# Two-round gather of the first chunk and an even spread of the later gathers in a three-layer cross network

**Profile.** One profiled execution on the slowest core, in us unless ns is written; L12 is line 12 of the kernel. 1 busy time (PEld: TensorE's weight loads), 2 busy tenths in 40 slices (PEclk: granted clock), 3 DMA queues, 4 the chain that ended last, 5 costly groups with the idle time before them and its releaser, 6 DMA issues.

```text
span 680.8 us, 11242 instructions
## 1 busy us (share of the span) xinstructions
PE 637.9 (94%) x2951; PEld 511.8 (75%) x2951; DVE 537.3 (79%) x1526; ACT 483.8 (71%) x1530; POOL 555.1 (82%) x538
## 2 busy tenths in 40 slices
PE   5539999999999999979999999999999999999977
PEld 5316878777778888867777888886777888887757
DVE  3937999998798888885789888888789888887550
ACT  3505888788888767657888767767888776767860
POOL 6878999999999999989789999996578666767550
PEclk9759999999999999997999999999999999999999
DMA  8297832055222321035312322025411221000000
GB/s 265 53 208 188 293 90 81 16 104 150 79 67 71 62 87 38 4 64 158 98 47 72 76 81 61 5 31 156 116 59 62 77 82 57 5 2 0 1 1 0
DMA packets 70930, 53.92 MB, mean 79 GB/s; under 512 B 55201, under 2 KB 57361, under 8 KB 70530
## 3 DMA queue, kind: packets, MB, share of 16 engines
q1 hardware_dynamic: 58482, 51.07, 26.1%
q0 software_dynamic: 4320, 1.11, 1.9%
q10 hardware_dynamic: 8064, 1.02, 1.0%
HBM read 49.90 MB, written 3.28 MB: 78 GB/s over the span
## 4 chain that ended last, share of the span: by engine, by line
POOL 46%; PE 39%; issue 5%; SPq 3%; ACT 3%; DMA 3%; DVE 1%; POOLq 0%; ACTq 0%; DVEq 0%
POOL scaled L439 17%; POOL e_next L413 16%; PE l_ps L851 9%; PE l_ps L853 9%; PE l_ps L852 9%; POOL scaled L441 6%; PE l_ps L864 4%; POOL scaled L443 3%; PE l_ps L872 3%; ACT scaled L520 2%; POOL xp L446 2%; POOL xd L453 2%; SPq L271 1%; PE l_ps L829 1%; PE l_ps L830 1%
## 5 line engine op out<-in xcount | busy, mean ns | idle before, releaser
L520 ACT ACTIVATE scaled<-l_ps,e_bd 128x128 f32<-128x128 f32 x1280 | 348.8, 385 | 98.4 <-PE l_ps L853 95.7
L730 DVE SCALAR_TENSOR_TENSOR xd<-l_ps,e_bd,xd 128x128 f32<-128x128 f32 x1152 | 332.0, 344 | 74.5 <-PE l_ps L853 69.6
L439 POOL TENSOR_TENSOR scaled<-scaled 128x512 f32<-128x512 f32 x192 | 244.0, 1295 | 58.3 <-ACT scaled L520 57.4
L851 PE MATMUL l_ps<-w1h,x1h 128*128 128x512 f32 (+1 forms) x640 | 281.1, 439 | 7.2 <-ACT scaled L520 5.5
L853 PE MATMUL l_ps<-w1h,x1l 128*128 128x512 f32 (+1 forms) x640 | 250.3, 391 | 0.0
L852 PE MATMUL l_ps<-w1l,x1h 128*128 128x512 f32 (+1 forms) x640 | 250.3, 391 | 0.0
L413 POOL DMA_INDIRECT e_next<-in_tbl,idx_all x135 | 134.3, 995 | 28.3 <-issue 16.0
L851 PEld LDWEIGHTS l_ps<-w1h,x1h 128*128 128x128 f32 x640 | 121.3, 190 | 45.4 <-ACT scaled L520 10.1
L853 PEld LDWEIGHTS l_ps<-w1h,x1l 128*128 128x128 f32 x640 | 120.8, 189 | 26.1
L852 PEld LDWEIGHTS l_ps<-w1l,x1h 128*128 128x128 f32 x640 | 121.6, 190 | 20.7
L441 POOL TENSOR_TENSOR scaled<-scaled 128x512 f32<-128x512 f32 x63 | 80.1, 1298 | 13.5 <-ACT scaled L520 13.2
(11 more groups left out here) (80 smaller groups left out, 410.8 us busy)
## 6 DMA issues: line engine op xcount, KB each, us to landing
shifted<-et_dram SPq DMA_DIRECT2D x48, 468.0 KB
base<-et_dram SPq DMA_DIRECT2D x16, 234.0 KB
base<-et_dram SPq DMA_DIRECT2D x92, 40.0 KB
shifted<-et_dram SPq DMA_DIRECT2D x92, 40.0 KB
gs<-in_f SPq DMA_DIRECT2D x1, 2496.0 KB, 15.2
w<-in_f SPq DMA_DIRECT2D x1, 2496.0 KB, 9.5
e_next<-in_tbl,idx_all POOLq DMA_INDIRECT x135
shifted<-et_dram SPq DMA_DIRECT2D x48, 44.0 KB
```

Of the source, the lines that this page charges most:

```text
L439: nc.gpsimd.tensor_tensor(s[step + 1], s[step], s[step + 1], ALU.add).then_inc(pool_added, 1)
L520: last = nc.scalar.activation(scaled[:, 2 * ja + tt, i * M:(i + 1) * M], l2_ps[:, 2 + tt, i * M:(i + 1) * M], ACT.Copy, scale=e[:, FOFF[j] ...
L730: nc.vector.scalar_tensor_tensor(out=acc, in0=y, scalar=e_col, in1=acc, op0=ALU.mult, op1=ALU.add).then_inc(fma_done, 1)
L851: nc.tensor.matmul(y, xh, w1h[:, rows], start=True, stop=False)
```

**Starting point.**

- median of 3 runs: 680.87 us
- profiled execution: 682.58 us, span 680.8 us, mean granted clock 0.975
- PE / PEld / DVE / ACT / POOL busy: 637.9 / 511.8 / 537.3 / 483.8 / 555.1 us
- chain that ended last: POOL 46%, PE 39%, issue 5%, SPq 3%, ACT 3%, DMA 3%
- first of the 18 gathers of chunk 0 on POOL (L413): starts at 3.27 us
- chunk 0 copied into `ep` (ACT, L542): starts at 31.89 us
- load of `e_bd` for chunk 0 issued: 37.41 us, landed 7.1 us later
- first product of layer 2 (PE, L851), first use of it (DVE, L726): 55.84 us, 56.89 us
- ACT waits for `base` of the next chunk: 0.2 us in 130 to 165, 5.7 us in 300 to 335, 2.5 us in 460 to 500

**Task.**

```python
e = jnp.stack([tbl_0[ids[:, 0]], ..., tbl_38[ids[:, 38]]], axis=1)   # 512 x 39 x 16
x0 = xk = e
for W in (f0, f1, f2):                     # (39*39, 128), (128*39, 128), (128*39, 128)
    z = jnp.einsum('bfd,bgd->bfgd', x0, xk).reshape(b, f * g, d)
    xk = jnp.einsum('bpd,pm->bmd', z, W)
    outs.append(xk)
z = jnp.sum(jnp.concatenate(outs, axis=1), axis=-1)                  # 512 x 384
h = jnp.maximum(jnp.concatenate([z, dense_ctx], axis=1) @ W_top1 + b_top1, 0.0)
h = jnp.maximum(h @ W_top2 + b_top2, 0.0)
y = h @ W_top3
```

**Modification.** Chunk 0's gathers of the large tables are split: rows 0 to 31 (group 0) of all 18 tables, then rows 32 to 127 of all 18, with indices from a tile of their own. Group 0's stores wait for the first round only; `keep_ep(0)`, and with it `e_bd`, waits for both. 10 gathers of chunk 1 (22 before) come ahead of the loop; the other 107 are dealt evenly over half groups 0 to 19. The small tables are cut as row mod 128 and row div 128, so the tables of 1250 rows have 10 candidates instead of 16, three tables to a round instead of two, and 7 rounds in all; the first rounds wait for the first table load alone. The low part of `w1` for fields 20 to 38 moves from GpSimd to VectorE, the sum `w0_s` behind the lookup. Of group 0's three `shifted` loads two go through ScalarE's queue (`load_part`, unchanged but for its `queue` argument). `keep_ep` of a later chunk moves from slot 28 to slot 31 of the chunk before.

```diff
-SMALL_K = {1000: 8, 1250: 16}
-W0_AFTER = 3
+SMALL_K = {1000: 8, 1250: 10}
+LO_SHIFT = 7
 W1_CUT = 20 * M
-EARLY = 22
+EARLY = 10
+GATHER_PHASES = 2 * GPC * (CHUNKS - 2) + 4
...
-EP_AT = 28
+EP_AT = 31
...
-    plan = {}
-    for c in range(1, CHUNKS):
-        todo = [(c, f) for f in range(F)]
-        if c == 1:
-            del todo[:EARLY]
-            phases = range(0, 5)
-        else:
-            first = 2 * GPC * (c - 2) + 5
-            phases = range(first, first + 2 * GPC)
-        n = -(-len(todo) // len(phases))
-        for i, x in enumerate(todo):
-            plan.setdefault((phases[i // n], i % n), []).append(x)
+    plan, per_phase = {}, collections.Counter()
+    todo = [(1, f) for f in range(EARLY, F)] + [(c, f) for c in range(2, CHUNKS) for f in range(F)]
+    for n, x in enumerate(todo):
+        phase = n * GATHER_PHASES // len(todo)
+        plan.setdefault((phase, per_phase[phase]), []).append(x)
+        per_phase[phase] += 1
     return plan
...
-            sp.wait_ge(gathered[0], gathers(0))
+            sp.wait_ge(gathered_first, 16 * len(others))
             sp.wait_ge(looked_kept, len(small))
             store_laps(sp, 0, 0)
             sp.wait_ge(eblk_zero, 1)
             load_base(0)
-            for h in range(len(PARTS)):
-                load_part(0, h)
+            load_part(sp, 0, 1)
             load_left(0)
-            load_part(1, 0)
-            load_part(1, 1)
+            load_part(sp, 1, 0)
+            load_part(sp, 1, 1)
             load_base(1)
-            load_part(1, 2)
+            load_part(sp, 1, 2)
             load_left(1)
...
-            def gather(c, f):
+            def gather(c, f, rows=slice(0, P)):
 
                 if c >= 2 and f == 0:
                     for n in range(GPC):
                         pool.wait_ge(et_stored[n], 32 * (c - 1))
                     pool.wait_ge(ep_ready, c - 1)
                 nc.gpsimd.indirect_dma_start(
-                    out=e_next[:, c % 2, f, :], out_offset=None, in_=tables[f],
-                    in_offset=bass.IndirectOffsetOnAxis(ap=idx_all[:, c, f:f + 1], axis=0)).then_inc(gathered[c % 2], 16)
+                    out=e_next[rows, c % 2, f, :], out_offset=None, in_=tables[f],
+                    in_offset=bass.IndirectOffsetOnAxis(ap=idx_rest[:, f:f + 1] if rows.start else
+                                                        idx_all[rows, c, f:f + 1], axis=0)
+                ).then_inc(gathered_first if rows.stop < P else gathered[c % 2], 16)
 
             pool.wait_ge(ids_in, 16)
             for f in others:
-                gather(0, f)
-
-            pool.wait_ge(w1h_ok, 2)
-            nc.gpsimd.tensor_tensor(w1l[:, W1_CUT:], w1_raw[:, W1_CUT:], w1h[:, W1_CUT:].bitcast(F32),
-                                    ALU.subtract).then_inc(w1l_ok, 1)
+                gather(0, f, slice(0, BPG))
+            pool.wait_ge(rest_in, 16)
+            for f in others:
+                gather(0, f, slice(BPG, P))
+
             for f in range(EARLY):
                 gather(1, f)
...
             def keep_ep(c):
 
                 act.wait_ge(gathered[c % 2], gathers(c))
-                if c > 0:
+                if c == 0:
+                    act.wait_ge(gathered_first, 16 * len(others))
+                else:
                     act.wait_ge(ep_stored, 16 * c)
                 nc.scalar.copy(ep[:, :, 0:F], e_next[:, c % 2].rearrange("p f d -> p d f")).then_inc(ep_ready, 1)
...
+            act.wait_ge(w1_in, 16)
+            nc.scalar.copy(w1h[:, 0:W1_CUT], w1_raw[:, 0:W1_CUT]).then_inc(w1h_ok, 1)
+            nc.scalar.copy(w1h[:, W1_CUT:], w1_raw[:, W1_CUT:]).then_inc(w1h_ok, 1)
             act.wait_ge(looked_kept, len(small))
             act.wait_ge(filled, 2)
+            load_part(act, 0, 0)
+            load_part(act, 0, 2)
+            act.wait_ge(w0_sum, 1)
+            nc.scalar.copy(w0h[:], w0_s).then_inc(w0h_ok, 1)
+            act.wait_ge(w0mix_ok, 1)
+            restored = slice(2 * LEFT // 32 * 32, 2 * LEFT)
+            nc.scalar.copy(w0h[restored, FULL * M:], w0_s[restored, FULL * M:]).then_inc(w0h_ok, 1)
             keep_ep(0)
             store_laps(act, 0, 1)
             store_ep(act, 0)
-            act.wait_ge(w0mix_ok, 1)
-            restored = slice(2 * LEFT // 32 * 32, 2 * LEFT)
-            nc.scalar.copy(w0h[restored, FULL * M:], w0_s[restored, FULL * M:]).then_inc(w0h_ok, 1)
+            store_laps(act, 0, 2)
             load_e(act, 0)
-            store_laps(act, 0, 2)
             store_laps(act, 0, 3)
             keep_x1_hi(0)
             keep_base(1)
...
-                nc.vector.tensor_scalar(cut[k][0].bitcast(I32), idx_small[k], k.bit_length() - 1, None,
+                nc.vector.tensor_scalar(cut[k][0].bitcast(I32), idx_small[k], P - 1, None,
+                                        ALU.bitwise_and).then_inc(cut_ok, 1)
+                nc.vector.tensor_scalar(cut[k][1].bitcast(I32), idx_small[k], LO_SHIFT, None,
                                         ALU.arith_shift_right).then_inc(cut_ok, 1)
-                nc.vector.tensor_scalar(cut[k][1].bitcast(I32), idx_small[k], k - 1, None,
-                                        ALU.bitwise_and).then_inc(cut_ok, 1)
...
-                if b == W0_AFTER:
-                    dve.wait_ge(w0_in, 32)
-                    nc.vector.tensor_tensor(w0_s, w0_a, w0_b, ALU.add).then_inc(w0_sum, 1)
...
+            dve.wait_ge(gathered_first, 16 * len(others))
+            dve.wait_ge(w0_in, 32)
+            nc.vector.tensor_tensor(w0_s, w0_a, w0_b, ALU.add).then_inc(w0_sum, 1)
+            for n, cut_at in enumerate((slice(0, W1_CUT), slice(W1_CUT, F * M))):
+                dve.wait_ge(w1h_ok, n + 1)
+                nc.vector.tensor_tensor(w1l[:, cut_at], w1_raw[:, cut_at], w1h[:, cut_at].bitcast(F32),
+                                        ALU.subtract).then_inc(w1l_ok, 1)
...
-            pe.wait_ge(tables_in, 16 * len(per_k))
             for b, (k, first_f, fs) in enumerate(batches):
+                if first_f == 0:
+                    pe.wait_ge(table_in[k], 16)
```

More of the change, by code:

```diff
@@ L1 @@
+import collections
 from contextlib import ExitStack
@@ L50 @@
 DENSE = 16
-DMA_ENGINES = 16
-SMALL_K = {1000: 8, 1250: 16}
-W0_AFTER = 3
+SMALL_K = {1000: 8, 1250: 10}
+LO_SHIFT = 7
 W1_CUT = 20 * M
-EARLY = 22
+EARLY = 10
+GATHER_PHASES = 2 * GPC * (CHUNKS - 2) + 4
 OLD_G, NEW_G = 5, 32
 F_AT, Z3_AT, MLP1_AT, RELU1_AT, MLP2_AT, RELU2_AT, MLP3_AT, Y_AT = 8, 21, 22, 26, 27, 29, 30, 31
-EP_AT = 28
+EP_AT = 31
 def rows_of(t):
@@ L175, in build @@
         idx_all = sb("idx_all", [P, CHUNKS, F], I32)
+        idx_rest = sb("idx_rest", [P - BPG, F], I32)
         e_next = sb("e_next", [P, 2, F, D])
@@ L231, in build @@
         small_ids_in = sem("small_ids_in")
-        rank_in, tables_in, cut_ok, cut_f32_ok = (sem(n) for n in ("rank_in", "tables_in", "cut_ok", "cut_f32_ok"))
+        rank_in, cut_ok, cut_f32_ok = (sem(n) for n in ("rank_in", "cut_ok", "cut_f32_ok"))
+        table_in = {k: sem(f"table_in{k}") for k in per_k}
         mask_ok = sem("mask_ok")
@@ L239, in build @@
         looked_kept = sem("looked_kept")
+        rest_in = sem("rest_in")
         ids_in, w0_in, w1_in, w2_in, top_in = (sem(n) for n in ("ids_in", "w0_in", "w1_in", "w2_in", "top_in"))
@@ L244, in build @@
         eblk_zero = sem("eblk_zero")
+        gathered_first = sem("gathered_first")
         gathered = [sem(f"gathered{n}") for n in range(2)]
@@ L287, in load_e, with lap_rows, load_part @@
             queue.dma_start(e_bd[:, c % 2], e_dram[c % 2].rearrange("(q p) f -> p q f", p=P)).then_inc(e_in, 16)
+        def lap_rows(G, at, dims):
+            lap = et_dram[G // GPC, G % GPC]
+            return bass.AP(tensor=lap.tensor, offset=lap.offset + at * COLS,
+                           ap=[[n * COLS, size] for n, size in dims[:-1]] + [[1, dims[-1] * COLS]])
+        def load_part(queue, G, h):
+            t0, t1 = PARTS[h]
+            queue.wait_ge(et_stored[G % GPC], 32 * (G // GPC + 1))
+            if G > 0:
+                queue.wait_ge(pairs_ok, KT * (G - 1) + t1)
+            queue.dma_start(shifted[0:MAIN, t0:t1, :].rearrange("p t n -> p (t n)"),
+                         lap_rows(G, t0, [(1, F), (FULL, KPT), t1 - t0])).then_inc(shifted_in[h], 16)
+            queue.dma_start(shifted[MAIN:P, t0:t1, :].rearrange("p t n -> p (t n)"),
+                         lap_rows(G, FULL * KPT + t0, [(1, SPARE), t1 - t0])).then_inc(shifted_in[h], 16)
         block = ctx.enter_context(nc.Block())
@@ L295, in _ @@
             sp.dma_start(rank, rank_d).then_inc(rank_in, 16)
+            sp.dma_start(idx_rest[:], ids[BPG:P, :]).then_inc(rest_in, 16)
             for k in per_k:
@@ L298, in _ @@
             for k in per_k:
-                sp.dma_start(small_tables[k], small_d[k]).then_inc(tables_in, 16)
+                sp.dma_start(small_tables[k], small_d[k]).then_inc(table_in[k], 16)
             sp.dma_start(w0_a, w0a_d).then_inc(w0_in, 16)
@@ L304, in _ @@
```

(10 more changed lines are left out.)

**Forecast.** GpSimd was taken to bound the sixteen-group loop until about 437 us, TensorE the last six groups. Terms: 680.9 + 13.9 + 13 + 2 - 15 - 3 = 692 us, range 684 to 700; slower 0.85.

**Effect.** Run time went up by 4.4%.

The changed kernel takes 711.33 us (median of 4 runs, 709.48 to 713.21) against 680.39 us: ratio 1.0442, 95% interval 1.0424 to 1.0459, so 30.9 us slower. The two profiled executions stand 26.9 us apart (709.48 against 682.58 us; spans 707.6 and 680.8), since the profiled one of before was among its longer ones and the profiled one of after its shortest.

The account below looks back on a forecast made before the run.

Parts of the forecast that it names:

- start: two rounds, and the rest of the change before the loop: Before the loop: lookup and first stores end some 4 us earlier, GpSimd is free near 61 against 63.48 us; taken as -3.
- chunk 1's last gather placed late, with the lower clock: Half group 4 to half group 5: GpSimd idle some 13 us, plus 2 for TensorE resuming at a lower clock.
- more gathers in the loop, less what is given back: In the sixteen-group loop: 107 gathers instead of 95 add 13.9 us, and 15 us come back later.
- the stall behind the late gather: In group 2 ScalarE waits at slot 8 behind group 4's base tile, leaving GpSimd newly idle some 13 us.
- the added load, until the stall: GpSimd's extra gathers in the loop at 1.16 us each; over the whole loop 12 more, +13.9 us.
- 15 us given back: Later chunks' two stalls shrink, half group 20 has no gathers, TensorE takes up the lag in the last six groups: -15.
- take up the lag: TensorE, said to limit the last six groups, absorbs the delay there; part of the 15 us given back.
- The route to 676 us: Strongest opposite case: 32-row gathers cost half, the loop starts 8 us earlier, the gather stall is absorbed; 676 us.
- the half group of lag: In the loop ScalarE, TensorE and VectorE run at most half a group ahead of GpSimd.

**Why the prediction was right and wrong.**

**The outcome and its cause.** A slowdown of 11 us to 692 us was forecast, with 700 as the upper end; it was 30.9 us, to 711.3. Two losses of nearly equal size make it. The gathers of chunk 0 in two rounds cost 15.2 us: with one round alone the changed kernel took 696.15 us. The place of chunk 1's last gather costs 14.2 us: with only chunk 1's gathers moved from half groups 0 to 5 into 0 to 3, and none removed, it took 697.1 us. With both edits together it took 681.68 us, the time of before (ratio 1.0011, 0.9994 to 1.0028).

Term by term, as far as the runs separate them:

| term | forecast, us | measured, us |
|---|---|---|
| start: two rounds, and the rest of the change before the loop | -3 | +15.2 - 3.5 = +11.7 |
| chunk 1's last gather placed late, with the lower clock | +13 + 2 = +15 | +14.5 (14.2 with two rounds) |
| more gathers in the loop, less what is given back | +13.9 - 15 = -1.1 | +3.5 |

The measured terms add up to the 29.7 us between 711.33 us and the 681.62 us of the kernel before beside these runs. Most of the error, some 15 of 19 us, lies in the start.

**Right: the stall behind the late gather, the main mechanism of the forecast.** It said that chunk 1's last gather moves from the first step of half group 4 to the second step of half group 5, that about 12 us of transfers follow it, and that ScalarE, whose copy of group 4's `base` stands ahead of its scaling in slot 8, would then hold up GpSimd for about 13 us, with 2 more for TensorE's lower clock. The profile shows the gather issued at 173.39 us, the base tile in at 184.5 us, ScalarE waiting 20.2 us, and GpSimd idle 11.9 us (13 forecast). TensorE stood still for 19.7 us; its granted clock was 0.50 over 170 to 185 us, 1.2 GHz, and the products that followed came 0.43 us apart until 190.4 us and 0.23 us apart after that, which is about the 2 us. In the kernel's time the late placing costs 14.2 us, where 13 + 2 had been forecast. The Trainium skill, in "Perfetto Trace Analysis", "DMA Instruction — SWDGE (GPSIMD)", says that the recorded end of such an instruction is the end of writing its descriptors, not of moving the data. The trace agrees: the record of the gather ends after 0.96 us, and its data were in 2.48 us after the issue, 1.5 us past that end.

**Right: the added load, until the stall.** With 2.7 gathers more per group at 1.16 us each, two groups should last 6.3 us longer; GpSimd's join of group 1 came 14.8 us later (147.81 against 132.97 us), of which 7.8 are the later start, so 7.0. These 7.0, the 7.8 of the start and ScalarE's 20.2 us of waiting make up the 35.0 us by which ScalarE went on later in group 2.

**Wrong, and the step that failed most: the start, -3 us where GpSimd's first add came 7.8 us later.** The forecast had both halves, that `ep` and `e_bd` wait for all 36 gathers and that this takes about 10 us more, and even put layer 2's scaling near 59 us if short gathers are no cheaper. Then it leaned to cheaper ones and took GpSimd's own release (near 61 us) for its start. But the start hangs on the scaled blocks, and so on `e_bd`, not on when GpSimd is free. A 32-row gather took 0.87 us against 0.94 for 128 rows, some 1.17 against 1.24 us with the gap, so halving the rows saves next to nothing; four of the second round took 1.6 to 2.4 us, so that it ended at 51.1 us and not 48. From `ep`'s copy at 52.47 us `e_bd` took 10.0 us to land, as forecast, and 12.2 us to its first use, at 64.67 us. And GpSimd, free at 63.6 us, had nothing to add: its first step needs two slots of scaled blocks, and it sat idle 7.75 us until 71.32 us. That the data were missing, and that `x1h`'s place in ScalarE's queue was not the cause, shows when `x1h`, the first copy of layer 1's result, is made ahead of the wait for the second round: TensorE started at 46.1 us, stopped after four blocks for 17.5 us while VectorE waited 18.3 us for `e_bd`, and the time was 711.36 us, unchanged. With one round `e_bd`'s load was issued at 43.10 us instead of 56.91, the first add came at 57.51 us instead of 71.32, and the kernel was 15.2 us faster: the loss at the start reaches the end in full. The Trainium skill, in "DMA: Bandwidth & Descriptors", "Anatomy of one DMA — SWDGE (gpsimd) path", splits such a transfer into a fixed part of about 2.0 us and one that grows with the bytes. The trace agrees in kind: what waited for the last gather of 32 rows went on 2.15 us after its issue (23.38 to 25.53 us), and the last one of 96 rows took 2.30 us.

**Wrong, but by less: 13.9 us of added gathers and 15 us given back.** Together they were put at -1.1 us. With one round and chunk 1 placed early, 107 gathers in the loop took 681.68 us; 95 after the old plan took 678.16 us (with the placing of the later chunks and `keep_ep`'s slot changed back as well): +3.5 us. No run parts the cost of the gathers from the return, so which of the two was mis-sized stays open.

What the changed kernel did get back its trace shows. From ScalarE's restart in group 2 to the end it was 530.8 us before and 522.6 us after, so 8.2 us came back, net of the lower clock and of the later gathers. It came at the two later chunk changes: ScalarE's copies of `base` lagged those of before by 36.3 us ahead of the first, by 29.4 us in the group after it, and by 26.5 us at the second. The waits for `base` there, 5.7 and 2.5 us before, shrank to 1.5 us and nothing, which is 6.7 us of it. The forecast let TensorE "take up the lag" of GpSimd, as if GpSimd alone had set the pace of before. But there was little below it: from 200 to 500 us of the kernel after TensorE is busy 299.7 of 300 us at a granted clock of 1.00, and its share of the whole kernel's chain is 69%. Nor was GpSimd the limit all through the loop of before: the chain of that kernel runs mainly through TensorE from 152 to 176 us and again from 307 to 353 us.

Put together from the two traces: +7.8 (start) + 7.0 (load of two groups) + 20.2 (ScalarE's wait) - 8.2 = +26.8 us, the difference of the two spans.

**The range.** 684 to 700 us held the stall but neither the two rounds' 15.2 us nor a net cost of the added gathers; both errors pointed to the fast side. The route to 676 us, with 32-row gathers at half cost and the stall absorbed by the half group of lag, had both of its conditions refused: 0.87 against 0.94 us, and 11.9 us of idle on GpSimd.

**What the change did gain.** With one round and the old plan, what is left is seven lookup rounds instead of eight, the loads on two queues and the move of `w1`'s low part. That kernel had its first store at 26.93 us (31.95 before) and took 678.16 us, ratio 0.995 (0.9931 to 0.9969). The two rounds brought the first store forward by 1.4 us more, to 25.53 us, and no time. The gain of 3.5 us was there, under two losses and the cost of the new plan, 33.2 us in all.

**What to carry to other kernels.**

When work is split so that its first part is ready sooner, look for whoever waits for all of it: here the split brought the first store forward by 1.4 us (25.53 against 26.93 us with one round) and put off the load of `e_bd`, which needs both rounds, by 13.8 us (56.91 against 43.10 us), because an instruction for a quarter of the rows cost nearly that of all of them. When background transfers are spread evenly, even load is not the measure but each batch's deadline: place the last one by what hangs on it (here 11 to 12 us of stores and loads, with an engine that stands in order behind them), and let the rest fill the gaps. And before crediting a later stage with taking up a delay, read how much idle the other engines have there; with TensorE busy throughout, what came back here was mostly the waits that vanished (they shrank by 6.7 us, and 8.2 us came back in all).

**What the runs showed of the hardware that was not expected.**

The issue cost of an indirect DMA hardly depended on its rows: 0.87 us for 32, 0.92 us for 96, 0.94 us for 128. In the kernel after, while SyncE and ScalarE issued their loads and stores, between 25 and 35 us, four gathers took 1.6 to 2.4 us; in the quiet stretch from 41.5 to 51 us all took 0.92. Whether the other queues were the reason no run tried. The same 320 KB load of `e_bd` landed 5.6 us after its issue in the kernel after, 7.1 us in the kernel before and 8.0 us with `x1h` copied first.
